# Column blocks for the FFN tiles' beta, sum and square, a last block in two column groups, and a last normalization on three engines

### What does this kernel compute?

```python
x = L0_attn_x                                   # (1, 8192, 2048) float32
x = x + layernorm(attn(layernorm(x)))           # local attention, 32 heads, window 8, projection + bias
# second half
xn  = layernorm(x) * ln_weight + ln_bias
out = (xn @ sign(weight).T) * max(abs(weight)) * gamma + beta     # 2048 -> 2048
x = x + layernorm(out)                          # layernorm: (v - mean) / sqrt(var + 1e-5), over 2048
```

### What does the change do?

From FFN tile 2 to tile 6, VectorE adds beta and sums right behind each block's eviction, and ScalarE squares block by block; the four partial sums of each are added, and the tile's scale and bias are made at the end of its own step. The residual addition of these tiles stands behind block 1 of the next tile and no longer behind block 2. Tiles 0 and 1 stay as they were. In tile 7 the fourth block's matmuls, eviction, addition and square are in two groups of 256 columns, in two banks. The final normalization of tile 7: VectorE centres and scales blocks 0 and 1, ScalarE scales and shifts blocks 2 and 3 in one operation each, with mean times scale made by a small operation first, and y is subtracted (it holds its negative) by GpSimd in block 2 and by VectorE in block 3. Semaphores and the small buffer `fin` (now 24 columns) are added or moved to suit.

```diff
@@ -397,6 +400,18 @@
 
     def job(j):
         return 0 <= j < NT
+
+    BY_BLOCKS = 2
+    CUTS = ((0, 512), (512, 512), (1024, 512), (1536, 256), (1792, 256))
+
+    def by_blocks(u):
+        return BY_BLOCKS <= u < NT - 1
+
+    def blocks_done(u, ng):
+        return 4 * (u - BY_BLOCKS) + ng + 1
+
+    def part_of(ap, i):
+        return ap[:, CUTS[i][0]:CUTS[i][0] + CUTS[i][1]]
 
     with nc.Block() as blk:
@@ -445,7 +460,10 @@
             for t_ in range(2, NT):
                 load_y(t_)
             for ng in range(4):
-                q.wait_ge(out_made, NT + ng)
+                if ng == 2:
+                    q.wait_ge(last_added, 1)
+                else:
+                    q.wait_ge(out_made, NT + (2 if ng == 3 else ng))
                 q.dma_start(out=block(out_hbm[OWN - 128:OWN, :], ng), in_=block(ft(NT - 1), ng)).then_inc(last_out, 16)
             q.wait_ge(last_out, 64)
@@ -553,6 +571,9 @@
                 if 0 <= u < NT - 1:
                     g_.wait_ge(out_made, u + 1)
                     g_.dma_start(out=out_hbm[128 * u:128 * u + 128, :], in_=ft(u)).then_inc(out_done[u % 3], 16)
+            g_.wait_ge(last_y, 1)
+            g_.wait_ge(last_scaled, 1)
+            g_.tensor_sub(block(ft(NT - 1), 2), block(ft(NT - 1), 2), block(yt(NT - 1), 2)).then_inc(last_added, 1)
             for i in range(3):
                 g_.wait_ge(out_done[i], 16 * len(range(i, NT - 1, 3)))
@@ -700,6 +721,18 @@
                     last = t.matmul(bank(i), attnT[:, kc * OWN + 128 * t_:kc * OWN + 128 * t_ + 128], rhs,
                                     start=(kc == 0), stop=(kc == 15))
                 if k1 == 16:
+                    last.then_inc(bank_mm, 1)
+
+            def last_group():
+
+                i = len(order) - 1
+                for e in range(2):
+                    c0, wd = CUTS[3 + e]
+                    t.wait_ge(evacd, i + e - NBANK + 1)
+                    for kc in range(16):
+                        last = t.matmul(bank(i + e)[:, 0:wd], attnT[:, kc * OWN + 896:kc * OWN + 1024],
+                                        Wf[:, kc * 2 * VROW + c0:kc * 2 * VROW + c0 + wd],
+                                        start=(kc == 0), stop=(kc == 15))
                     last.then_inc(bank_mm, 1)
 
             t.wait_ge(ident_in_sem, 16)
@@ -783,7 +816,9 @@
                 if stage == "f":
                     t.wait_ge(xn_tr[t_], 16)
                 for ng in range(4):
-                    if gidx[(stage, t_, ng)] >= len(lead):
+                    if stage == "f" and t_ == NT - 1 and ng == 3:
+                        last_group()
+                    elif gidx[(stage, t_, ng)] >= len(lead):
                         tail_mm(gidx[(stage, t_, ng)], 0, 16)
 
         @blk.scalar
@@ -908,7 +943,7 @@
                     s.activation(junk[:], at(j), AF.Square, accum_out=sc(j, 4)).then_inc(a_sq, 1)
                 for i in todo:
                     sign(i)
-                if 0 <= u < NT - 1:
+                if 0 <= u < BY_BLOCKS:
                     s.wait_ge(f_made, u + 1)
                     if job(j):
                         s.wait_ge(a_sq, j + 1)
@@ -919,30 +954,45 @@
                     s.activation(junk[:], ft(u), AF.Square, accum_out=sc(u, 14)).then_inc(f_sq, 1)
                 if job(j):
                     rstd(sc(j, 7), sc(j, 6), j + 1, a_var, epsv).then_inc(a_rstd, 1)
+                if 0 <= u < BY_BLOCKS:
+                    rstd(sc(u, 14), sc(u, 14), u + 1, f_var, epsv).then_inc(f_rstd, 1)
                 if 0 <= u < NT - 1:
-                    rstd(sc(u, 14), sc(u, 14), u + 1, f_var, epsv).then_inc(f_rstd, 1)
                     s.wait_ge(f_bias, u + 1)
                     s.activation(ft(u), ft(u), AF.Identity, bias=sc(u, 15), scale=sc(u, 14)).then_inc(f_normed, 1)
-                if u == NT - 2:
-                    s.wait_ge(f_sq, NT - 1)
+                w = u + 1
+                if by_blocks(w):
+                    if w == BY_BLOCKS:
+                        s.wait_ge(f_sq, BY_BLOCKS)
+                    else:
+                        s.wait_ge(blk_sq, blocks_done(w - 1, 3))
                     for ng in range(4):
-                        if ng == 3:
+                        s.wait_ge(blk_made, blocks_done(w, ng))
+                        s.activation(block(junk, ng), block(ft(w), ng), AF.Square,
+                                     accum_out=sc(w, 4 + ng)).then_inc(blk_sq, 1)
+                    rstd(sc(w, 14), sc(w, 14), w + 1, f_var, epsv).then_inc(f_rstd, 1)
+                if w == NT - 1:
+                    s.wait_ge(blk_sq, blocks_done(NT - 2, 3))
+                    for i in range(len(CUTS)):
+                        if i == 2:
                             s.wait_ge(y_in[(NT - 1) % 2], 16 * ((NT - 1) // 2 + 1))
                             s.activation(yt(NT - 1), yt(NT - 1), AF.Identity, bias=sc(NT - 1, 8), scale=-1.0
                                          ).then_inc(last_y, 1)
-                        s.wait_ge(last_made, ng + 1)
-                        s.activation(block(junk, ng), block(ft(NT - 1), ng), AF.Square,
-                                     accum_out=fin[:, 4 + ng:5 + ng]).then_inc(last_sq, 1)
+                        s.wait_ge(last_made, i + 1)
+                        s.activation(part_of(junk, i), part_of(ft(NT - 1), i), AF.Square,
+                                     accum_out=fin[:, 5 + i:6 + i]).then_inc(last_sq, 1)
                 if u == NT - 1:
-                    s.wait_ge(last_sq, 4)
+                    s.wait_ge(last_sq, 5)
                     s.wait_ge(f_var, NT)
-                    s.wait_ge(s_own.sem, s_own.on(s.activation(fin[:, 11:12], fin[:, 7:8], AF.Ln, bias=fin[:, 12:13],
+                    s.wait_ge(s_own.sem, s_own.on(s.activation(fin[:, 14:15], fin[:, 9:10], AF.Ln, bias=fin[:, 13:14],
                                                               scale=1.0 / D)))
-                    s.activation(fin[:, 11:12], fin[:, 11:12], AF.Exp, scale=-0.5).then_inc(f_rstd, 1)
+                    s.activation(fin[:, 15:16], fin[:, 14:15], AF.Exp, scale=-0.5).then_inc(f_rstd, 1)
+                    s.wait_ge(f_rstd, NT)
                     s.wait_ge(last_mean, 1)
+                    s.wait_ge(s_own.sem, s_own.on(s.activation(fin[:, 17:18], fin[:, 16:17], AF.Identity,
+                                                              scale=fin[:, 15:16])))
                     for ng in (2, 3):
-                        s.activation(block(ft(u), ng), block(ft(u), ng), AF.Identity,
-                                     bias=fin[:, 13:14]).then_inc(last_centred, 1)
+                        s.activation(block(ft(u), ng), block(ft(u), ng), AF.Identity, scale=fin[:, 15:16],
+                                     bias=fin[:, 17:18]).then_inc(last_scaled, 1)
                 if job(j):
                     s.wait_ge(y_made, j + 1)
                     s.wait_ge(a_sq, j + 1)
@@ -1110,6 +1160,12 @@
                 v.wait_ge(sq_sem, n)
                 v.tensor_scalar(var, squares, 1.0 / D, total_, ALU.mult, ALU.subtract).then_inc(var_sem, 1)
 
+            def scaled_mean(u):
+
+                v.wait_ge(f_rstd, u + 1)
+                then(v.tensor_mul(sc(u, 15), sc(u, 15), sc(u, 14)))
+                v.tensor_scalar(sc(u, 15), sc(u, 15), sc(u, 8), -1.0, ALU.add, ALU.mult).then_inc(f_bias, 1)
+
             v.wait_ge(projb_in, 16)
             for stage, t_, ng in lead:
                 evac(t_, ng)
@@ -1124,12 +1180,21 @@
                             v.wait_ge(y_out, 16 * (s_ - 2))
                         if ("p", s_, ng) not in lead:
                             evac(s_, ng)
-                    elif s_ < SLOTS:
+                    elif s_ < SLOTS and (u, ng) != (NT - 1, 3):
                         evac_ffn(u, ng)
-                    if u == NT - 1:
+                    if by_blocks(u):
                         v.wait_ge(evacd, gidx[("f", u, ng)] + 1)
                         v.scalar_tensor_tensor(block(ft(u), ng), block(ft(u), ng), 1.0, block(bet, ng), ALU.mult, ALU.add,
-                                               accum_out=fin[:, ng:ng + 1]).then_inc(last_made, 1)
+                                               accum_out=sc(u, ng)).then_inc(blk_made, 1)
+                    if u == NT - 1:
+                        for i in ((3, 4) if ng == 3 else (ng,)):
+                            n = gidx[("f", u, ng)] + (1 if i == 4 else 0)
+                            if ng == 3:
+                                v.wait_ge(bank_mm, n + 1)
+                                v.tensor_mul(part_of(ft(u), i), bank(n)[:, 0:CUTS[i][1]], part_of(gam, i)).then_inc(evacd, 1)
+                            v.wait_ge(evacd, n + 1)
+                            v.scalar_tensor_tensor(part_of(ft(u), i), part_of(ft(u), i), 1.0, part_of(bet, i),
+                                                   ALU.mult, ALU.add, accum_out=fin[:, i:i + 1]).then_inc(last_made, 1)
 
                 if s_ == 3:
                     v.wait_ge(amaxed, 32)
```

(64 more changed lines are left out.)

### What does the profiler show before the change?

The page is one execution under the profiler, slowest core; times in us unless marked ns, Lnnn a source line. Parts: engine busy times, 40 slices in busy tenths (PEclk is TensorE's granted clock), DMA queues, the critical chain, the costliest instruction groups (busy, mean ns, idle before and its releaser), DMA issues.

```text
span 661.5 us, 12799 instructions; the slowest of 8 cores (658.1 to 661.5 us)
## 1 busy us (share of the span) xinstructions
PE 621.4 (94%) x3664; PEld 330.6 (50%) x3664; DVE 412.8 (62%) x798; ACT 340.2 (51%) x1016; POOL 244.2 (37%) x394
## 2 busy tenths in 40 slices
PE   0799999999999999999999999899999999999990
PEld 0544444445666666666666666444444444444440
DVE  5975100203667777777777777532888884776766
ACT  3352000101778888888888888812544341424344
POOL 6112132122766777766676776700010010000000
PEclk9999999999999999999999999999999999999996
DMA  7999959920346666565566663795768869547465
GB/s 218 266 242 228 159 90 154 169 49 1 65 96 122 118 121 125 127 128 129 128 128 123 123 125 82 128 162 167 212 191 240 202 191 355 126 127 221 161 174 207
DMA packets 35028, 102.24 MB, mean 155 GB/s; under 512 B 18946, under 2 KB 18946, under 8 KB 28674
## 3 DMA queue, kind: packets, MB, share of 16 engines
q0 software_dynamic: 10944, 67.11, 45.2%
q1 hardware_dynamic: 24018, 34.31, 20.8%
HBM read 114.00 MB, written 16.78 MB: 198 GB/s over the span
## 4 chain that ended last, share of the span: by engine, by line
PE 81%; DMA 10%; DVE 3%; issue 2%; ACT 2%; POOL 0%; DVEq 0%; ACTq 0%; POOLq 0%
PE bank L631 33%; PE bank L700 26%; PE bank L592 14%; DMA xbuf<-x_shard 5%; DMA Wp<-proj_wt 5%; PE bank L647 2%; PE bank L655 2%; PE bank L668 2%; ACT junk L919 1%; DVE bnst L963 1%; ACT fbuf L925 1%; PE bank L608 1%; DVE fbuf L1103 1%; PE bank L656 0%; DVE fbuf L1204 0%
## 5 line engine op out<-in xcount | busy, mean ns | idle before, releaser
L631 PE MATMUL bank<-lnT,wbf 128*128 128x512 bf16 (+2 forms) x1280 | 248.4, 338 | 0.0
L631 PEld LDWEIGHTS bank<-lnT,wbf 128*128 128x128 bf16 x1280 | 122.8, 98 | 83.6
L893 ACT ACTIVATE tstrip<-tstrip,soft 128x144 f32<-128x144 f32 x256 | 103.0, 403 | 37.4 <-DVE soft L1083 36.5
L478 POOL TENSOR_TENSOR tstrip<-tstrip,maskb 128x288 f32<-128x288 f32 x128 | 93.3, 730 | 75.0 <-DVE tstrip L1006 74.8
L700 PE MATMUL bank<-Wp,attnT 128*128 128x512 bf16 x512 | 112.9, 379 | 1.5 <-DMA Wp<-proj_wt 1.0
L592 PE MATMUL bank<-vwbf,lnT 128*128 128x512 bf16 x512 | 112.9, 381 | 0.0
L700 PE MATMUL bank<-Wf,attnT 128*128 128x512 fp8e4 x512 | 110.7, 379 | 0.0
L1006 DVE TENSOR_TENSOR tstrip<-bank,maskm 128x288 f32<-128x288 f32 x128 | 58.1, 454 | 49.5 <-PE bank L647 48.0
L700 PEld LDWEIGHTS bank<-Wf,attnT 128*128 128x128 bf16 x512 | 50.1, 98 | 60.4
L700 PEld LDWEIGHTS bank<-Wp,attnT 128*128 128x128 bf16 x512 | 49.6, 98 | 60.5 <-issue 2.4
L592 PEld LDWEIGHTS bank<-vwbf,lnT 128*128 128x128 bf16 x512 | 49.9, 98 | 59.4 <-issue 1.4
(11 more groups left out here) (109 smaller groups left out, 683.8 us busy)
## 6 DMA issues: line engine op xcount, KB each, us to landing
fwstage<-ffn_wt SPq DMA_DIRECT2D x32, 512.0 KB, 6.5
wbf<-qk_strips POOLq DMA_DIRECT2D x32, 512.0 KB, 6.7
xbuf<-x_shard POOLq DMA_DIRECT2D x8, 1024.0 KB, 17.6
Wp<-proj_wt POOLq DMA_DIRECT2D x4, 2048.0 KB, 33.7
xre<-x_shard POOLq DMA_DIRECT2D x8, 1024.0 KB, 8.1
y_scratch<-abuf POOLq DMA_DIRECT2D x8, 1024.0 KB, 5.0
ybuf<-y_scratch SPq DMA_DIRECT2D x8, 1024.0 KB, 8.3
out<-fbuf POOLq DMA_DIRECT2D x7, 1024.0 KB, 10.1
```

Of the source, the lines that this page charges most:

```text
L478: g_.tensor_add(ts3(g)[:, 2 * i:2 * i + 2, :], ts3(g)[:, 2 * i:2 * i + 2, :], window(maskb, g, i)).then_inc(biased, 1)
L631: last = t.matmul(qkbanks[gg % 3][:, 0:wd], wslot(2 * ph + is_k)[:, kc * 128:(kc + 1) * 128], lnT[:, kc * TOK + c0:kc * TOK + c0 + wd], st ...
L893: last = s.activation(ts3(m)[:, u, :], ts3(m)[:, u, :], AF.Exp, bias=neg_max(m)[:, u:u + 1], accum_out=total(m)[:, u:u + 1])
```

### What were the times without the change?

| | |
|---|---|
| time, median of 3 runs | 663.44 us |
| span of the profiled execution (slowest core, core 1) | 661.5 us |
| spans of the 8 cores | 658.1 to 661.5 us |
| TensorE (PE) busy | 621.4 us, 94% of the span |
| VectorE (DVE) busy | 412.8 us, 62% |
| ScalarE (ACT) busy | 340.2 us, 51% |
| GpSimd (POOL) busy | 244.2 us, 37% |
| mean granted TensorE clock, by core | 0.989 to 0.993 |
| last four stores (SyncE), 256 KB each, issue to landing | 2.6 us |
| stores of tiles 0 to 6 (GpSimd), 1024 KB each, issue to landing | 10.1 us |

### What was predicted before the run?

The prediction took VectorE, running behind TensorE, to bound the kernel's end; 3.8 (backlog) + 0.6 (split block) - 0.2 (smaller matmuls) + 0.4 (normalization) = 4.6 us off 663.4 gave 658.8 us, between 657.2 and 660.6.

### Did it help?

About level: a run takes 0.32% less time than it did.

| | before | after |
|---|---|---|
| time, median | 663.37 us | 661.24 us |
| ratio of the times | | 0.9968 (0.9957 to 0.998) |
| closing wait of GpSimd (its DRAIN) beyond its last operation or last awaited landing | 6.26 us | 6.28 us |

The change is faster by 2.1 us, 0.32%. In the profiled execution after the change (665.39 us, above the median) cores 4 and 5 ran some microseconds behind in the dense stages; the other six span 657.0 to 659.4 us, and the end is read on core 2, the slowest of them.

The account below looks back on a forecast made before the run.

Parts of the forecast that it names:

- The pace of VectorE: FFN tiles with the beta addition in blocks: 10.6 us a tile against 11.32; five such tiles win some 3.5 us.
- The worth of the backlog: Before the last eviction: VectorE's lag behind TensorE about gone, eviction starting as its matmuls end, 3.8 us less.
- The split of the last block: Tile 7's last block: halving its eviction and addition (0.68 and 0.69 us) gives 0.6 us more gain.
- smaller matmuls: Tile 7's halved last block on TensorE: may cost 0.2 us.
- The final normalization: Tile 7, last addition's end to last output operation's end: 5.1 us before, about 4.7 after, gain 0.4.
- two stores queueing behind each other: Inside the estimate of about 4.7 us for the final normalization: the last two stores, 0.5 us.
- the missing term: From VectorE's last output operation to the program's end: no term in the sum, so a change of 0.

### Why the prediction had the direction right and the size wrong

The prediction was 658.8 us, between 657.2 and 660.6, that is 4.6 faster; measured were 661.24 us, 2.1 faster. The direction was right, the time lies outside the range, and the forecast gain was over twice the measured one.

**The main cause, and the step that failed.** The prediction took the time from VectorE's last output operation to the end as the same before and after; it has no term for it in its sum ("all on the path that sets the end"). That path does not end on VectorE and its stores: GpSimd sets the end of this program. Its closing DRAIN ends 6.26 to 6.29 us after the last thing that GpSimd does or waits for. Before the change that was the landing of tile 6's store; after it, it is the subtraction of block 2, which the change gave to GpSimd and which ends only 0.55 us before VectorE's last output operation. From that operation to the end the kernel took 4.85 us before (median of the cores) and 5.97 after, though on core 2 SyncE's last store had landed 3.5 us before GpSimd's DRAIN was over. With block 2's subtraction on VectorE and all else of the change kept, the kernel took 658.0 us in place of 661.6; adding to that a GpSimd memset of 0.10 us, at the time when block 1 is out, brought it to 660.2. (In all these experiments plain copies stood for the transposing DMAs; by itself this made the changed kernel 0.3 us slower and the kernel before 0.6.)

**The pace of VectorE: right.** Estimated were 10.6 us a tile with column blocks, against 11.32; the residual additions of core 3 start 10.58 us apart after (617.78 and 628.36). TensorE needs some 13.4 us a tile (67 matmuls in 14.00 us, 64 a tile), so VectorE was catching up on TensorE at either pace; what the faster pace decides is whether it has caught up by the last block. It has: the last eviction starts 0.11 us after TensorE's last matmul.

**The worth of the backlog: too large.** The 3.8 us were those of the slowest core; the median core had 2.46, and gained 2.35. When the backlog is gone, each core is bound by its own last matmul, and in the profile of before three other cores had a later last matmul than the slowest one (up to 646.61, where it had 646.08). A wait that differs among cores can be worth less than its value on the worst core.

**The split of the last block: right.** Expected was 0.6 us less in eviction and addition (0.53 measured: 1.48 to 0.95), and a cost of 0.2 for smaller matmuls: 32 of them take 3.66 us, against some 3.3 to 3.5 for 16 of 512 columns (67 such matmuls in 14.00 us before, 146 in 31.67 us after).

**The final normalization: wrong in sign.** Expected were 0.4 us less, in a sum that also held 0.5 for two stores queueing behind each other; from the last addition to VectorE's last output operation alone it takes 0.34 more (5.17 to 5.51), where the sum without the stores had some 4.2. The 0.5 did not show: SyncE had its stores landed 2.6 us after VectorE's last output operation (median), against 3.0 before. The sum had one subtraction of 0.7 to 1.3 us. The one on GpSimd took 1.73, the one on VectorE 1.62. GpSimd's runs from 651.16 to 652.89, VectorE's from 651.82 to 653.44, and two such subtractions on VectorE alone took 1.28 together. So VectorE's was done 0.55 us after GpSimd's end, as if it had stood still until then. The Trainium skill says so of the port that both share (page "SBUF — State Buffer", section "Terms": the lock is held for the full instruction and "the loser **fully blocks**"); the trace agrees with it here. GpSimd's own 1.73 us may hold a wait of the same kind: it was issued while VectorE's scaling and subtraction of block 1 ran, which ended at 651.78, and it ended 1.11 us behind that, where GpSimd's two-operand products of 128x512 earlier in this profile (bfloat16 results) took 1.04 us each. No run tests this by itself. So the subtraction moved to GpSimd to run beside VectorE did not run beside it.

**What the missing term hid.** The last store took 2.6 us to land before the change; the rest of the time behind VectorE's last operation was GpSimd's DRAIN, which stands in no busy row, because a queue's DRAIN does not count as busy. This hid two things. The kernel before had 1.65 us between SyncE's readiness and the end, so the column blocks had more to win than was forecast: alone they brought 5.7 us (663.95 to 658.28, both with the plain copies), of which 2.3 lie behind VectorE's last output operation. And the rest of the change lost 3.3 of it again; moving block 2's subtraction off GpSimd won back 3.6. Moving only tile 6's store in the kernel before from GpSimd to SyncE took off 2.3 us.

**The account in us.** From the slowest core before (core 1) to the slowest undisturbed core after (core 2), one profiled execution each:

| | forecast | measured |
|---|---|---|
| TensorE's last matmul | +0.2 | +0.78 |
| backlog | -3.8 | -3.69 |
| eviction and addition of the last block | -0.6 | -0.51 |
| final normalization | -0.4 | +0.33 |
| behind VectorE's last output operation | 0 | +1.01 |
| sum | -4.6 | -2.08 |

Of the 2.5 us that are missing, 1.0 lie behind VectorE's last output operation (the DRAIN), 0.7 in the normalization, and 0.6 in a last matmul that ends later on the core that is now the slowest; how much of that is the smaller matmuls is open. Two kernels came to the forecast time, the column blocks alone (658.3) and the whole change without GpSimd's subtraction (658.0). That is in part luck: both also gained 2.2 to 2.3 us behind VectorE's last operation, which the forecast did not have.

### What carries over to other kernels?

Ask of the end of a program which engine closes last, and look at the closing block's line in the profile, since a closing DRAIN counts as no engine's busy time. On GpSimd it cost 6.2 to 6.3 us in all kernels here, whatever came before it, so let GpSimd's last instruction and last awaited landing lie at least as much earlier than the last store lands: last stores go to SyncE, and last pieces of arithmetic stay off GpSimd, even small ones. Work moved to GpSimd to run beside VectorE should be priced as one after the other when both read two tensors from SBUF, as the two subtractions did here.

### What did the runs show of the hardware?

- GpSimd's closing DRAIN takes 6.26 us after a wait for a landing (6.18 us in the kernel where SyncE issued the last tile's store), and ends 6.27 to 6.29 us after a subtraction of 1.73 us or a memset of 0.10 us. In the same profiles SyncE's takes 7 to 13 ns, and those of TensorE, ScalarE and VectorE end within 0.1 us of the end of their last operation. What GpSimd's does in this time no run here shows, nor whether a program in which GpSimd issues no DMA has it. The Trainium skill (page "VectorE: DVE Perf Modes", section "The DRAIN you can't avoid") has the DRAINs of the runtime's preamble and postamble at about 12 ns on all 5 engines. The ones here stand in the program's own closing block; SyncE's is of that size, and GpSimd's, in this place, is some 500 times as long.
- A float32 subtraction of 128x512 with both operands in SBUF took 0.64 us on VectorE alone, and 1.62 when it was issued 0.66 us behind one on GpSimd. The one on GpSimd took 1.73 us, issued 0.62 us before the end of a VectorE operation that also reads two tensors from SBUF.
